# Weights of a later stage prepared in another stage, loads in another order, and a second pass interleaved tile by tile

## The edit

In the first stage, the three weights are no longer loaded, summed or rounded. Inputs arrive in six groups of batches in place of four, and the sync engine issues its transfers in another order. Batch 0's first pass writes the two 1024-column tiles of the second pass, four heads at a time, in place of sixteen 512-column tiles. For later batches the first pass is spread one matmul at a time, with its two buffers swapped, around the two tiles of the second pass, and the weighing stands between these. The division by the sums comes one batch later. In the mixture stage, groups 1 to 3 each prepare one weight: a load into a buffer that the selection matrix has left, a sum on ScalarE, a matmul for the mean, and three rounding steps on VectorE. The hardware loops of that stage become unrolled code.

```diff
-    LOADS = ((0, 1), (1, 4), (4, 8), (8, 16))
+    LOADS = ((0, 1), (1, 2), (2, 4), (4, 8), (8, 12), (12, 16))
...
-            for i in range(3):
-                sp.dma_start(bit_f[i], shared["bit_dram"][i]).then_inc(s["bit_in"], 16)
...
-            for b in range(B + 2):
+            for b in range(B + 3):
                 if 0 < b and b + 2 < B:
                     store_qk(b + 2)
-                if b >= 2:
+                if 1 <= b <= B:
+                    store_pv(b - 1)
+                if 0 < b and b + 2 < B:
+                    load_qk(b + 2)
+                if 1 <= b <= B:
+                    move_sums(b - 1)
+                if 2 <= b <= B + 1:
                     store_inverse(b - 2)
...
-                tc, g, pair = i // (2 * GROUPS), i // 2 % GROUPS, i % 2
+                tc, g, pair = i // (2 * GROUPS), i // 2 % GROUPS, 1 - i % 2
...
+            def first_pass1(tile):
+                tc, g = tile // GROUPS, tile % GROUPS
+                if tile == 0:
+                    wait(pe, s["kq_in"], 16 * KQ_DMAS)
+                wait(pe, s["mx_done"], 2 * (tile - 1))
+                for pair in range(2):
+                    last = nc.tensor.matmul(p2[tile % 2][:, pair * 512:(pair + 1) * 512], qst[0][:, g, tc * P:(tc + 1) * P],
+                                            kst[0][:, g, 2 * pair:2 * pair + 2, :], start=True, stop=True)
+                last.then_inc(s["p1_ready"], 2)
...
                 for j in range(GH):
-                    count = PASS1[j] if n < B else 0
+                    if more:
+                        pass1(n, 4 * j)
                     pass2(b, 2 * j)
-                    pass2(b, 2 * j + 1)
-                    for k in range(count):
-                        pass1(n, done)
...
+                    if more:
+                        pass1(n, 4 * j + 1)
                     if j > 0:
                         weigh(b, j - 1)
-                if n < B:
+                    if more:
+                        pass1(n, 4 * j + 2)
+                    pass2(b, 2 * j + 1)
...
+                    if more:
+                        pass1(n, 4 * j + 3)
+                if more:
                     transpose_max(n)
                 weigh(b, 3)
...
-            act.wait_ge(s["consts_in"], 16 * 6)
+            act.wait_ge(s["gates_in"], 32)
             nc.scalar.activation(gates[:], gates[:], ACT.Tanh).then_inc(s["gate_done"], 1)
-            for i in range(3):
-                sum_bit_weights(i)
-            act.wait_ge(s["bit_sums"], 3)
             shift(0)
...
-                if 3 <= b < 12:
-                    round_bit_weights(b - 3)
...
+            def round_bit_weights(i, step):
+                wait(dve, s["bit_chain"], 5 * i + 2 + step)
+                if step == 0:
+                    nc.vector.tensor_scalar(bit_f, bit_f, bit_scale[:, i:i + 1], 1.0, ALU.mult, ALU.min).then_inc(s["bit_chain"], 1)
...
+                    if not first:
+                        if j == 12:
+                            bit_scales(n - 1)
+                        if j in (13, 14, 15):
+                            round_bit_weights(n - 1, j - 13)
...
-            with dve.Fori(1, GROUPS_OF_TILES - 1) as n:
+            for n in range(1, GROUPS_OF_TILES - 1):
                 group(n, False, False)
...
+                    if not first and j == 5:
+                        sum_bit_weights(n - 1)
```

More of the change, by code:

```diff
@@ L118, in attention0 @@
     part = sb("a_part", [P, D])
[L120 to L123, removed]
     p1 = [ps(f"a_p1{i}", 512) for i in range(2)]
@@ L219, in load_inverse, with load_group @@
                 sp.dma_start(rinv[b % 2][:], rep_dram.ap()[b]).then_inc(s["rinv_in"], 16)
-            load_x(0)
-            load_ctx(0)
-            load_mask(0)
-            sp.dma_start(mask_in, mask.rearrange("b o t -> (b o) t")).then_inc(s["mrow_in"], 16)
[L225 to L230, removed]
+            def load_group(i):
+                load_x(i)
+                load_ctx(i)
+                load_mask(i)
+            load_group(0)
+            sp.dma_start(mask_in, mask.rearrange("b o t -> (b o) t")).then_inc(s["mrow_in"], 16)
+            load_group(1)
+            sp.wait_ge(s["zero_done"], 5)
             sp.dma_start(km_dram.ap(), mask_rows[:, 0:2, :].bitcast(F32)).then_inc(s["mstore_in"], 16)
@@ L234, in _ @@
                          mask_rows[:, 3:4, :].broadcast_to([B, HEADS0, D]).bitcast(F32)).then_inc(s["mstore_in"], 16)
-            load_x(1)
-            load_ctx(1)
-            load_mask(1)
+            sp.dma_start(ident[:], shared["ident_dram"]).then_inc(s["consts_in"], 16)
             store_qk(0)
             load_qk(0)
+            for dst, src in ((w_sb[:, 2, :], wv), (bv_row[:].unsqueeze(1), bv.partition_broadcast(P)),
+                             (mask_col[:], shared["mask_col_dram"])):
+                sp.dma_start(dst, src).then_inc(s["consts_in"], 16)
             store_qk(1)
-            load_x(2)
-            load_ctx(2)
-            load_mask(2)
+            load_group(2)
             load_qk(1)
+            for dst, src in ((gates[:].unsqueeze(1), shared["gates_dram"].partition_broadcast(P)), (gate_mask[:], mask_c)):
+                sp.dma_start(dst, src).then_inc(s["gates_in"], 16)
+            load_group(3)
             store_qk(2)
-            load_x(3)
-            load_ctx(3)
-            load_mask(3)
             load_qk(2)
-            for i in range(3):
-                sp.dma_start(bit_f[i], shared["bit_dram"][i]).then_inc(s["bit_in"], 16)
-            for b in range(B + 2):
+            load_group(4)
+            load_group(5)
+            for b in range(B + 3):
                 if 0 < b and b + 2 < B:
                     store_qk(b + 2)
-                if b >= 2:
+                if 1 <= b <= B:
[5 more added lines that the diff above has]
+                if 2 <= b <= B + 1:
                     store_inverse(b - 2)
                 if 1 <= b <= B:
-                    store_pv(b - 1)
-                if b >= 2:
+                    load_sums(b - 1)
+                if 2 <= b <= B + 1:
                     repeat_inverse(b - 2)
-                if 0 < b and b + 2 < B:
-                    load_qk(b + 2)
-                if b >= 2:
                     load_inverse(b - 2)
[L266 to L270, removed]
             for j in range(M_STAGES):
@@ L342, in weigh @@
                 last.then_inc(s["pv_done"], 1)
[L344 to L352, removed]
+            pe.wait_ge(s["set_done"], 3)
+            pe.wait_ge(s["weights_in"], 80)
             project_qk(0)
             project_qk(1)
-            project_qk(2)
-            wait(pe, s["consts_in"], 16 * 6)
+            for tile in range(8):
+                first_pass1(tile)
+                if tile == 3:
+                    project_qk(2)
+            pe.wait_ge(s["consts_in"], 16 * 4)
+            transpose_max(0)
             project_v(0)
-            for i in range(16):
-                pass1(0, i)
-            transpose_max(0)
             for b in range(B):
                 n = b + 1
-                done = 0
+                more = n < B
                 for j in range(GH):
-                    count = PASS1[j] if n < B else 0
+                    if more:
+                        pass1(n, 4 * j)
                     pass2(b, 2 * j)
-                    pass2(b, 2 * j + 1)
-                    for k in range(count):
-                        pass1(n, done)
[L371 to L377, removed]
+                    if more:
+                        pass1(n, 4 * j + 1)
                     if j > 0:
                         weigh(b, j - 1)
-                if n < B:
+                    if more:
+                        pass1(n, 4 * j + 2)
+                    pass2(b, 2 * j + 1)
+                    if more and j == 0:
+                        project_v(n)
+                    if j == 2 and b + 3 < B:
+                        project_qk(b + 3)
+                    if more:
+                        pass1(n, 4 * j + 3)
+                if more:
                     transpose_max(n)
@@ L388, in row_statistics @@
                 a, z = LOADS[i]
-                dve.wait_ge(load_in[i], 48)
+                if i:
+                    dve.wait_ge(load_in[i], 48)
+                else:
+                    dve.wait_ge(s["x_in"], 16)
                 for b in range(a, z):
@@ L449, in _ @@
             normalise(0)
-            dve.wait_ge(s["set_done"], 4)
+            dve.wait_ge(s["set_done"], 3)
             full_qk(0)
@@ L465, in _ @@
-            dve.wait_ge(s["set_done"], 5)
+            for tile in range(8):
+                first_reduce_max(tile)
+                if tile == 2:
+                    row_statistics(2)
+                    normalise(2)
+                if tile == 4:
+                    full_qk(2)
+            value_bias(0)
             for b in range(B):
                 n = b + 1
-                done = 0
                 for j in range(GH):
[L471 to L475, removed]
```

(69 more changed lines are left out.)

162 lines of the change are left out of this document (76 added, 86 removed).

## The program it belongs to

```python
# first attention, per batch: 16 heads of 8, 256 positions on both sides
dot = jnp.einsum('bhdt,bhds->bhts', q, k) / math.sqrt(HEAD_DIM)
dot = mask * dot - (1.0 - mask) * NEG
amap = jax.nn.softmax(dot, axis=-1) * mask
out = jnp.einsum('bhts,bhds->bhdt', amap, v)
# mixture: top 2 of 8 experts, and a shared expert
cur = jax.nn.silu(gate) * up @ down_proj[e].T
out = out + cur * combine[:, e:e + 1]
# last layer: each of the three weights
scale = 1.0 / jnp.clip(jnp.mean(jnp.abs(w)), EPS)
q = jnp.round(jnp.clip(w * scale, -1.0, 1.0)) / scale
```

## Where the time went without the edit

| what | value |
|---|---|
| median of 3 executions | 1347.74 us (1346.1 to 1348.16) |
| profiled execution, time / span | 1346.53 / 1344.7 us |
| TensorE busy | 1108.7 us (82%) |
| VectorE busy | 822.9 us (61%) |
| ScalarE busy | 581.4 us (43%) |
| GpSimd busy | 398.1 us (30%) |
| mean granted TensorE clock | 0.941 |

### One profiled run, no edit

One profiled execution on the slowest core, in us unless ns is written; L12 is line 12 of the kernel. 1 busy time (PEld: TensorE's weight loads), 2 busy tenths in 40 slices (PEclk: granted clock), 3 DMA queues, 4 the chain that ended last, 5 costly groups with the idle time before them and its releaser, 6 DMA issues. The chain is left out here.

```text
span 1344.7 us, 19980 instructions
## 1 busy us (share of the span) xinstructions
PE 1108.7 (82%) x6391; PEld 823.2 (61%) x6398; DVE 822.9 (61%) x1590; ACT 581.4 (43%) x878; POOL 398.1 (30%) x509
## 2 busy tenths in 40 slices
PE   2379867778682799999999956999999999998576
PEld 1145544444451477777777844888888878887254
DVE  1466554454461566555455445777787778777787
ACT  5056533433443344232232234544454445444575
POOL 5122465465423000000000002433343344342562
PEclk9999978877897799999999977999999999999899
DMA  6813323323333121000000021000000000000001
GB/s 201 259 50 110 103 68 106 97 68 113 90 85 99 60 82 59 1 0 0 0 0 1 0 77 49 5 5 9 4 4 8 4 4 4 4 0 0 5 25 35
DMA packets 47646, 63.68 MB, mean 47 GB/s; under 512 B 9472, under 2 KB 37040, under 8 KB 47040
## 3 DMA queue, kind: packets, MB, share of 16 engines
q1 hardware_dynamic: 46864, 62.75, 16.0%
q10 hardware_dynamic: 720, 0.14, 0.1%
HBM read 43.41 MB, written 21.82 MB: 49 GB/s over the span
## 5 line engine op out<-in xcount | busy, mean ns | idle before, releaser
L423 DVE TENSOR_REDUCE a_mx<-a_p 128x2 f32<-128x512 f32 x256 | 165.9, 686 | 111.8 <-PE a_p L306 111.5
L511 ACT ACTIVATE a_probs<-a_p 128x1024 f32<-128x1024 f32 x128 | 123.8, 1020 | 171.7 <-PE a_p L325 171.7
L1699 POOL TENSOR_SCALAR c_ms<-c_ssq 128x4 f32<-128x4 f32 x80 | 16.3, 204 | 588.0 <-DVE c_ssq L1450 588.0
L306 PE MATMUL a_p<-a_kst,a_qst 128*128 128x512 f32 x256 | 119.6, 527 | 69.6 <-DVE a_mx L423 51.7
L1108 ACT ACTIVATE m_sg<-m_g 128x512 f32<-128x512 f32 x68 | 40.7, 598 | 195.2 <-PE m_g L816 195.2
L1007 DVE TENSOR_TENSOR m_sg<-m_sg,m_u 128x512 f32<-128x512 f32 x68 | 46.8, 688 | 127.6 <-PE m_u L816 119.4
L306 PEld LDWEIGHTS a_p<-a_kst,a_qst 128*128 128x128 f32 x256 | 51.4, 219 | 114.1 <-DVE a_mx L423 95.5
L325 PE MATMUL a_p<-a_qst,a_kst 128*128 128x256 f32 x512 | 86.2, 316 | 26.4 <-ACT a_qst L504 24.1
L325 PEld LDWEIGHTS a_p<-a_qst,a_kst 128*128 128x128 f32 x512 | 75.7, 215 | 50.1 <-ACT a_qst L504 33.3
L1291 PE MATMUL c_pj<-c_w_hi,c_in_hi 128*128 128x512 f32 x192 | 84.9, 442 | 10.4 <-DVE c_w_lo L1433 7.1
L1596 ACT ACTIVATE c_sq<-c_pj 128x512 f32<-128x512 f32 x80 | 47.8, 597 | 98.6 <-PE c_pj L1293 98.6
(11 more groups left out here) (251 smaller groups left out, 2772.2 us busy)
## 6 DMA issues: line engine op xcount, KB each, us to landing
a_qk_scratch<-a_split SPq DMA_DIRECT2D x16, 768.0 KB, 3.4
stage<-in_mix_w_dram SPq DMA_DIRECT2D x17, 384.0 KB, 3.1
a_qst<-a_qk_scratch SPq DMA_DIRECT2D x16, 384.0 KB
a_kst<-a_qk_scratch SPq DMA_DIRECT2D x64, 96.0 KB
stage<-in_att_w_dram SPq DMA_DIRECT2D x10, 512.0 KB, 4.0
a_pv_scratch<-a_pvs SPq DMA_DIRECT2D x16, 256.0 KB, 3.2
a_bit_f<-in_bit_w_dram SPq DMA_DIRECT2D x2, 1024.0 KB, 15.3
a_rep_scratch<-a_inv_scratch SPq DMA_DIRECT2D x16, 128.0 KB, 2.5
```

The costliest lines, as they stand in the source:

```text
L306: nc.tensor.matmul(p1[pair][:], qst[n % 3][:, g, tc * P:(tc + 1) * P], kst[n % 3][:, g, 2 * pair:2 * pair + 2, :], start=True, stop=True). ...
L423: nc.vector.tensor_reduce(mx[:, tc, head:head + 2], p1[pair][:].rearrange("p (h s) -> p h s", h=2), AX.X, ALU.max).then_inc(s["mx_done"], 1)
L511: nc.scalar.activation(probs[tile % 4][:].rearrange("p k c t -> p (k c t)"), p2[tile % 2][:], ACT.Exp).then_inc(s["exp_done"], 1)
```

## Timing with the edit

New time over old: 0.9209, so faster.

The kernel takes 1241.14 us (1240.13 to 1242.07) where it took 1347.95 beside it: a ratio of 0.9209, 95% interval 0.9193 to 0.9224. The profiled execution has a span of 1240.1 us against 1344.7.

The account below looks back on a forecast made before the run. The first stage was held by ScalarE's shift queued behind late weight sums and by GpSimd's roundings; 1347.7 - 31 (start) - 71 (batches) + 5 (mixture stage) gives 1250 us, with 1232 to 1274 holding it 8 times in 10.

Parts of the forecast that it names:

- the start: First stage: batch 0's second pass, no longer behind three weight sums, starts at about 42 us, 31 earlier.
- the batches: First stage: with nothing heavy left on GpSimd, every batch takes 17.0 to 17.9 us, saving 71 us in all.
- the loss of 5: Mixture stage: sums on ScalarE and nine roundings on VectorE fall mostly into slack; about 5 us are lost.
- eight slow batches at 7 us: First stage: eight batches slowed while GpSimd rounds weights each save about 7 us, about 56 together.
- Three more batches and the better order: First stage: the last three batches and the better order save about 15 us more.
- The reason given for the slow batches: First stage: a GpSimd rounding of 7.1 us stands directly ahead of a later batch's low part, hence its store and reload.
- the rival in the prediction: Sync-queue transfers keep batches at 24.8 us and VectorE's roundings stall TensorE: about 1387 us; slower given 0.03.

## Review

### Why the prediction was right, term by term

The prediction was 1250 us with 1232 to 1274; 1241.1 was measured. The main cause of the outcome: the last layer's weights left the first stage. With their loads, sums and roundings moved to the mixture stage and nothing else changed, the kernel took 1260.8 us, 87 of the 107 us. The sum came nearer than its terms: the start gave 5 us less than forecast, the batches 11 more, and the loss of 5 did not come. That the first two are of opposite sign is luck.

- The start, forecast at 31 us, with batch 0's second pass at about 42. The first shift of the maxima no longer stands behind three sums whose loads landed at 65.9 us. Shift and second pass came 26.0 us earlier, the second pass at 47.2. What the forecast left out is VectorE's waiting amid batch 0's first pass for batch 2's rows and their inverse root, and two normalisings of 3.57 us beside a clearing on GpSimd. With batch 2's work placed behind that pass, the constants written earlier and the clearings moved, the first shift came at 35.3 us.
- The batches, forecast at 71 us, with 17.0 to 17.9 us each. From the first to the last shift it was 330.5 us before and 248.1 after, so 82.4 us, with 16.3 us in an ordinary batch. The term was too small mainly because it counted eight slow batches at 7 us, 56 in all. The trace of before has nine (23.1 to 25.6 us), as many as rounding steps, and with the weights moved alone these nine took 63.8 us less. Three more batches and the better order were to give about 15 us: the batches outside these nine gave 1.2 with the weights moved, and the other parts of the change, which took a batch from 17.7 to 16.5 us on average, gave 17.4.
- The reason given for the slow batches was that GpSimd's 7.1 us of rounding delays the low part of a later batch, and so its store and reload. That is true only together with a second wait, which the prediction left out. GpSimd waited 10.8 us in the same round for inverse sums whose transfers stand behind that store, so a round was 24.8 us. And the late reload was only one of two ways to TensorE, with 1.8 us of waiting a batch. The other was VectorE, which waited 6.1 us a batch for the sums ahead of the next maxima; TensorE's wait for these rose from 1.4 to 3.8 us a batch. Nine extra operations of 7.09 us at the same place in the changed kernel cost nothing (1241.2 us), because its division by the sums comes a batch later. With the division put back beside them it was 1337.8 us. And with all roundings left in the kernel before, the later division alone brought it to 1283.7 us once VectorE's product of the sums was out of the rounding's way. Taking away either half opens the loop; the rival in the prediction, transfers that hold the batches whatever GpSimd does, was half of the truth and not a rival.
- The later division pays without the roundings too. With the division put back alone the changed kernel took 1268.4 us, 27 more: a batch was 18.6 us on average, with 11.8 us of GpSimd waiting for the inverse sums, and TensorE's own pace of 16.3 us is below that.
- The loss in the mixture stage, forecast at 5 us, did not come. Without any preparation there the kernel took 1242.2 us. VectorE's rounding steps take 1.22 to 1.28 us each, not GpSimd's 7.1, and fit into the stage's slack as the sums do (1.90 us each, and 0.19 to read the result). The first transpose of that stage starts 107.3 us earlier than before, and the last addition of its third group's output 107.9 us earlier.
- The profiled spans differ by 104.6 us. The 3.3 us between are lost behind the mixture stage, where the change alters no code: 0.4 us at the start of the second attention, 1.5 in its last batch (12.6 before, 14.1 after), and 1.4 in the last stage. The granted clock was 1.00 in that batch before and 0.89 after, and 0.99 and 0.96 over the last 70 us. With the extra GpSimd work, which alters none of that code either, the batch took 12.6 us at 1.00 and the kernel 1241.2, so these microseconds differ between profiled executions and are not shown to be the change's.

One part of the change, the weighing placed between two tiles of the second pass, is no gain as placed. With every weighing behind both tiles the kernel took 1228.4 us, and with only the third of each batch moved there 1229.8. TensorE waited 0.8 us a batch for the last row maximum before it could transpose, and the weighing fills that wait. All weighings moved and the other start together took 1220.4 us.

### What to carry to other kernels

Where a batch is slow, write down one whole round of the engine that looks busy, its waits included: here 24.8 us were 7.1 of work nobody needed there and 10.8 of waiting for transfers that the same round had started, and either leaving out the work or dividing by the sums a batch later was enough to bring a batch to about 18 us. Then place independent work where the last result of a round is awaited (a weighing ahead of the transpose gave 11 to 13 us), and move preparation into a stage whose engines have slack, since there it cost nothing.

### What the runs showed of the hardware that was not expected

- A GpSimd operation can hold up one on VectorE. A VectorE product of 128x32 with both operands in SBUF took 3.83 us beside a GpSimd scaling of 128x2048 and 0.36 us when moved away from it; a VectorE scaling of 128x256 took 3.57 us beside a GpSimd clearing of 3.5 us and 0.41 us without. VectorE's 256 reductions of the scores, some of them beside roundings, took 0.66 to 0.69 us each in the kernel before. The Trainium skill, page "SBUF — State Buffer", section "Who interferes with whom", says that VectorE and GpSimd share one pair of ports as an exclusive lock, which scalings in a two-port mode, and operations with two SBUF inputs beside a GpSimd operation that reads SBUF, compete for, while reductions on trn2 never do. The three observations fit that; which mode the scaling ran in no trace shows. The Trainium skill, same page, section "SBUF: two separate sides", says that whichever starts first has the pair for the whole instruction. The scaling fits: it ended at 17.51 us, the clearing at 17.37. The product does not: it ended at 222.17 us, while the record of the GpSimd scaling runs to 224.71. GpSimd's spans are rough in this profile, so that stays open.
- The same 128x2048 rounding step takes 7.1 us on GpSimd and 1.22 to 1.28 us on VectorE.
